# DLRM forward pass: 64 embedding rows of every second block fetched by SyncE, one row at a time

### What does this kernel compute?

```python
h = jax.nn.relu(dense_x @ bw1 + bb1)
x_bottom = jax.nn.relu(h @ bw2 + bb2)
field_idx = jnp.arange(NUM_SPARSE)[None, :]
sparse_embs = emb_tables[field_idx, sparse_x]
combined = jnp.concatenate([x_bottom[:, None, :], sparse_embs], axis=1)
interactions = jnp.einsum('bfd,bgd->bfg', combined, combined)
rows, cols = np.triu_indices(N_FIELDS, k=1)
x_int = interactions[:, rows, cols]
x_final = jnp.concatenate([x_bottom, x_int], axis=-1)
t = jax.nn.relu(x_final @ tw1 + tb1)
t = jax.nn.relu(t @ tw2 + tb2)
logits = t @ tw3 + tb3
return jax.nn.sigmoid(logits)
```

### Which lines change?

Of each odd block (the second of a pair) the 13th gather takes only its first 64 rows. The other 64 rows are fetched by SP's queue, one DMA of 512 bytes per row, with the byte offset in a register. VectorE works out all 1024 byte offsets at the start, on one partition, from an input that holds these indices; SP loads 16 offsets into 16 registers at a time. The 13th tile of odd blocks gets a buffer of its own, `direct`, with two halves that odd blocks use in turn. After each 64 rows SP waits until all have landed. The loops of GpSimd and TensorE now take two pairs per turn.

```diff
+            sp.dma_start(direct_sb[:], direct_index).then_inc(s_direct_in, 16)
...
+            def sixteen_rows(i, half, g, reuse):
+
+                with ExitStack() as held:
+                    at_regs = [held.enter_context(sp.register(f"direct_at{half}_{reuse}_{g + k}")) for k in range(LOAD)]
+                    sp.load(at_regs, direct_at[:, bass.ds(i * HALF + g, LOAD)])
+                    for k in range(LOAD):
+                        at = sp.snap(at_regs[k], donate=True, min_val=0, max_val=(FIELDS * VOCAB - 1) * ROW_BYTES)
+                        sp.dma_start(direct[HALF + g + k:HALF + g + k + 1, half, :].bitcast(U8),
+                                     table_bytes[bass.ds(at, ROW_BYTES)].rearrange("(a n) -> a n", a=1)
+                                     ).then_inc(s_direct, 16)
+
+            def direct_rows(i, half, reuse):
+
+                if reuse:
+                    sp.wait_ge(s_trans, NT * 2 * (i - 1))
+                    sp.nop(nofuse=True)
+                for g in range(0, HALF, LOAD):
+                    sixteen_rows(i, half, g, reuse)
+                sp.wait_ge(s_direct, 16 * HALF * (i + 1))
+                sp.nop(nofuse=True)
+
+            sp.wait_ge(s_direct_at, 1)
+            direct_rows(0, 0, False)
+            direct_rows(1, 1, False)
+            with sp.Fori(1, PAIRS // 2) as u:
+                direct_rows(2 * u, 0, True)
+                direct_rows(2 * u + 1, 1, True)
...
-                for k in range(GATHERS):
+                for k in range(GATHERS - par):
                     nc.gpsimd.indirect_dma_start(
                         gathered[:, par, k, :], None, table,
                         bass.IndirectOffsetOnAxis(rows[:, par, k:k + 1], 0)).then_inc(s_gather[par][k], 16)
+                if par == 1:
+
+                    nc.gpsimd.indirect_dma_start(
+                        direct[0:HALF, half, :], None, table,
+                        bass.IndirectOffsetOnAxis(rows[0:HALF, par, GATHERS - 1:], 0)).then_inc(s_gather[par][-1], 16)
...
+            def direct_addresses():
+
+                dve.wait_ge(s_direct_in, 16)
+                idx = direct_sb[:, PAIRS * HALF:]
+                nc.vector.tensor_scalar(direct_wrap[:], idx, 0.0, float(VOCAB), ALU.is_lt,
+                                        ALU.mult).then_inc(s_direct_math, 1)
...
+                    to = t_bank[c % 2][:, (k - k0) * P:(k - k0 + 1) * P]
+                    pe.wait_ge(s_gather[par][k], 16 * (2 * turn + 1 + odd))
+                    tile = gathered[:, par, k, :]
+                    if (par, k) == (1, GATHERS - 1):
+                        pe.wait_ge(s_direct, 16 * HALF * (2 * turn + 1 + odd))
+                        tile = direct[:, int(odd), :]
+                    last = nc.tensor.transpose(to, tile, ident[:])
```

More of the change, by code:

```diff
@@ L8 @@
 U32 = mybir.dt.uint32
+U8 = mybir.dt.uint8
 ALU = mybir.AluOpType
@@ L17, with dlrm_kernel @@
 BANK = 512
-def dlrm_kernel(nc, xT, index, emb, bw1, bb1, bw2, bb2, tw1, tb1, tw2, tb2, tw3, tb3, out):
+ROW_BYTES = 4 * P
+LOAD = 16
+HALF = P // 2
+def dlrm_kernel(nc, xT, index, direct_index, emb, bw1, bb1, bw2, bb2, tw1, tb1, tw2, tb2, tw3, tb3, out):
     DENSE, SAMPLES = xT.shape
@@ L43, in dlrm_kernel @@
     PAIRS = BLOCKS // 2
+    TURNS = PAIRS // 2
     RUN = -(-FIELDS // QUADS)
@@ L111, in dlrm_kernel @@
         gathered = sb("gathered", [P, 2, GATHERS, EMB])
+        direct_sb = sb("direct_sb", [1, 2 * PAIRS * HALF], I32)
+        direct_wrap = sb("direct_wrap", [1, PAIRS * HALF])
+        direct_low = sb("direct_low", [1, PAIRS * HALF])
+        direct_bytes = sb("direct_bytes", [1, PAIRS * HALF])
+        direct_at = sb("direct_at", [1, PAIRS * HALF], I32)
+        direct = sb("direct", [P, 2, EMB])
         vecs = sb("vecs", [P, 2, BLOCK, QUAD])
@@ L145, in dlrm_kernel @@
         s_gather = [[sem(f"s_gather{p}_{k}") for k in range(GATHERS)] for p in range(2)]
+        s_direct_in = sem("s_direct_in")
+        s_direct_math = sem("s_direct_math")
+        s_direct_at = sem("s_direct_at")
+        s_direct = sem("s_direct")
         s_trans = sem("s_trans")
@@ L161, in dlrm_kernel @@
         table = emb.rearrange("f v d -> (f v) d")
+        table_bytes = emb.rearrange("f v d -> (f v d)").bitcast(U8)
         out_row = out.rearrange("(a s) o -> a (s o)", a=1)
@@ L225, in _, with gather_block @@
                                     pattern=[[-1, P]], channel_multiplier=1).then_inc(s_ident, 1)
-            def gather_block(b, par, reuse):
+            def gather_block(b, par, reuse, half=0):
                 pool.wait_ge(s_rows, b + 1)
@@ L235, in gather_block @@
                         bass.IndirectOffsetOnAxis(rows[:, par, k:k + 1], 0)).then_inc(s_gather[par][k], 16)
+                if par == 1:
+                    nc.gpsimd.indirect_dma_start(
+                        direct[0:HALF, half, :], None, table,
+                        bass.IndirectOffsetOnAxis(rows[0:HALF, par, GATHERS - 1:], 0)).then_inc(s_gather[par][-1], 16)
             gather_block(0, 0, False)
[L238 to L241, removed]
+            gather_block(1, 1, False, 0)
+            gather_block(2, 0, True)
+            gather_block(3, 1, True, 1)
+            with pool.Fori(1, TURNS) as t:
+                gather_block(4 * t, 0, True)
+                gather_block(4 * t + 1, 1, True, 0)
+                gather_block(4 * t + 2, 0, True)
+                gather_block(4 * t + 3, 1, True, 1)
         @block.scalar
@@ L320, in table_rows @@
                                                in1=index_sb[:, 0:GATHERS], op0=ALU.max, op1=ALU.add).then_inc(s_rows, 1)
+            def direct_addresses():
[3 more added lines that the diff above has]
+                                        ALU.mult).then_inc(s_direct_math, 1)
+                dve.wait_ge(s_direct_math, 1)
+                nc.vector.scalar_tensor_tensor(out=direct_low[:], in0=idx, scalar=float(VOCAB - 1),
+                                               in1=direct_wrap[:], op0=ALU.min, op1=ALU.add).then_inc(s_direct_math, 1)
+                dve.wait_ge(s_direct_math, 2)
+                nc.vector.tensor_scalar(direct_bytes[:], direct_low[:], 0.0, float(ROW_BYTES), ALU.max,
+                                        ALU.mult).then_inc(s_direct_math, 1)
+                dve.wait_ge(s_direct_math, 3)
+                nc.vector.tensor_tensor(out=direct_at[:], in0=direct_bytes[:], in1=direct_sb[:, 0:PAIRS * HALF],
+                                        op=ALU.add).then_inc(s_direct_at, 1)
             def hidden_relu(i):
@@ L384, in _ @@
             nc.vector.memset(tw1_pair[:], 0.0).then_inc(s_pair_zero, 1)
+            direct_addresses()
             dve.wait_ge(s_dots_zero, 1)
@@ L409, in bottom_layer, with transposes @@
                 last.then_inc(s_bot_sum, 1)
-            def transposes(b, par, c, turn, first):
+            def transposes(b, par, c, turn, odd, first):
                 if c >= 2:
@@ L419, in transposes @@
                 for k in range(k0, k1):
-                    pe.wait_ge(s_gather[par][k], 16 * (turn + 1))
-                    last = nc.tensor.transpose(t_bank[c % 2][:, (k - k0) * P:(k - k0 + 1) * P],
-                                               gathered[:, par, k, :], ident[:])
+                    to = t_bank[c % 2][:, (k - k0) * P:(k - k0 + 1) * P]
[5 more added lines that the diff above has]
+                    last = nc.tensor.transpose(to, tile, ident[:])
                 last.then_inc(s_trans, 1)
@@ L466, in layer3, with pair @@
                                  start=True, stop=True).then_inc(s_top3_sum, 1)
-            def pair(i, first=False, second=False, last=False):
-                transposes(2 * i, 0, 0, i, first)
+            def pair(turn, odd, first=False, second=False, last=False):
+                i = 2 * turn + odd
+                transposes(2 * i, 0, 0, turn, odd, first)
                 if not first:
@@ L473, in pair @@
                     products(2 * i - 1, 1, 4, first)
-                transposes(2 * i, 0, 1, i, first)
+                transposes(2 * i, 0, 1, turn, odd, first)
                 if not first:
@@ L477, in pair @@
                 bottom_layer(i)
-                transposes(2 * i, 0, 2, i, first)
+                transposes(2 * i, 0, 2, turn, odd, first)
                 if not first:
@@ L482, in pair @@
                 products(2 * i, 0, 1, first)
-                transposes(2 * i, 0, 3, i, first)
+                transposes(2 * i, 0, 3, turn, odd, first)
                 if not first:
@@ L486, in pair @@
                 products(2 * i, 0, 2, first)
-                transposes(2 * i + 1, 1, 0, i, False)
+                transposes(2 * i + 1, 1, 0, turn, odd, False)
                 products(2 * i, 0, 3, first)
@@ L495, in pair @@
                     for c in range(1, NT):
-                        transposes(2 * i + 1, 1, c, i, False)
+                        transposes(2 * i + 1, 1, c, turn, odd, False)
                         products(2 * i + 1, 1, c, False)
```

(12 more changed lines are left out.)

### Where does the old version spend its time?

One profiled execution on the slowest core, in us unless ns is written; L12 is line 12 of the kernel. 1 busy time (PEld: TensorE's weight loads), 2 busy tenths in 40 slices (PEclk: granted clock), 3 DMA queues, 4 the chain that ended last, 5 costly groups with the idle time before them and its releaser, 6 DMA issues.

```text
span 542.9 us, 8674 instructions
## 1 busy us (share of the span) xinstructions
PE 393.2 (72%) x1888; PEld 313.4 (58%) x1888; DVE 289.5 (53%) x1461; ACT 325.4 (60%) x1618; POOL 397.2 (73%) x423
## 2 busy tenths in 40 slices
PE   1667769686787777868687777786768776787756
PEld 1556557564665656647575656665557564665554
DVE  3264755546475454755546474454755546475443
ACT  1365765647666464765647576565766647576563
POOL 7777777777777777777777777777777777777750
PEclk9975857567576765768566685757757576576855
DMA  3211111111111111112111111111111111111110
GB/s 79 84 53 52 53 56 53 54 53 51 51 53 53 53 53 53 49 53 53 53 53 53 51 50 53 53 53 53 53 50 51 53 53 53 53 53 49 53 46 0
DMA packets 15172, 28.51 MB, mean 53 GB/s; under 512 B 7836, under 2 KB 8365, under 8 KB 15138
## 3 DMA queue, kind: packets, MB, share of 16 engines
q0 software_dynamic: 13312, 27.29, 17.9%
q1 hardware_dynamic: 1850, 1.11, 0.8%
HBM read 28.01 MB, written 0.01 MB: 52 GB/s over the span
## 4 chain that ended last, share of the span: by engine, by line
POOL 61%; issue 28%; ACT 3%; DMA 3%; PE 3%; DVE 1%; POOLq 0%
POOL gathered L233 61%; DMA gathered<-in_emb,rows 3%; ACT dots L257 3%; PE p_bank L438 2%; DVE dots L350 1%; PE top_bank L452 1%; ACT vecs L249 1%; PE t_bank L421 0%; DMA index_sb<-in_index 0%; DVE wrap L314 0%; POOLq L239 0%; PE top_bank L460 0%; PE top_bank L465 0%; ACT prob L262 0%; DVE clipped L316 0%
## 5 line engine op out<-in xcount | busy, mean ns | idle before, releaser
L233 POOL DMA_INDIRECT gathered<-in_emb,rows x416 | 393.7, 946 | 127.2 <-issue 126.3
L350 DVE COPY dots<-p_bank 26x28 f32<-26x28 f32 (+3 forms) x1280 | 240.8, 188 | 140.2 <-PE p_bank L438 122.3
L257 ACT COPY dots<-p_bank 26x28 f32<-26x28 f32 (+3 forms) x1280 | 243.3, 190 | 67.1 <-PE p_bank L438 51.7
L421 PE MATMUL t_bank<-ident,gathered 128*128 128x128 f32 x416 | 148.1, 394 | 133.0 <-DMA gathered<-in_emb,rows 131.6
L438 PE MATMUL p_bank<-vecs 128*128 128x104 f32 x1024 | 192.7, 352 | 6.8 <-ACT vecs L249 4.5
L421 PEld LDWEIGHTS t_bank<-ident,gathered 128*128 128x128 f32 x416 | 73.9, 185 | 194.8 <-DMA gathered<-in_emb,rows 189.6
L438 PEld LDWEIGHTS p_bank<-vecs 128*128 128x128 f32 x1024 | 175.1, 259 | 16.7 <-issue 8.4
L249 ACT COPY vecs<-t_bank 128x494 f32<-128x494 f32 (+3 forms) x320 | 76.7, 304 | 135.9 <-PE t_bank L421 134.7
L452 PE MATMUL top_bank<-dots,tw_pair 128*128 128x128 f32 x224 | 49.5, 412 | 1.4 <-ACT dots L257 1.4
L452 PEld LDWEIGHTS top_bank<-dots,tw_pair 128*128 128x128 f32 x224 | 48.6, 326 | 1.7 <-DVE dots L350 1.7
L337 DVE TENSOR_SCALAR top<-top_bank,tb_sb 128x128 f32<-128x128 f32 x16 | 5.6, 351 | 73.8 <-PE top_bank L452 73.8
(11 more groups left out here) (20 smaller groups left out, 37.2 us busy)
## 6 DMA issues: line engine op xcount, KB each, us to landing
gathered<-in_emb,rows POOLq DMA_INDIRECT x416, 2.5
tw_pair<-tw_tri SPq DMA_DIRECT2D x3, 91.0 KB
index_sb<-in_index SPq DMA_DIRECT2D x1, 195.0 KB, 2.6
bw_sb<-in_bw SPq DMA_DIRECT2D x1, 128.0 KB
xT_sb<-in_xT SPq DMA_DIRECT2D x1, 104.0 KB
tw_pair<-tw_tri SPq DMA_DIRECT2D x1, 65.0 KB
tw_dense<-in_tw SPq DMA_DIRECT2D x1, 64.0 KB
bb_sb<-in_bb SPq DMA_DIRECT2D x3, 0.5 KB
```

Source lines behind the costliest of these rows:

```text
L233: nc.gpsimd.indirect_dma_start(gathered[:, par, k, :], None, table, bass.IndirectOffsetOnAxis(rows[:, par, k:k + 1], 0)).then_inc(s_gather ...
L257: last = nc.scalar.copy(to, at)
L350: last = nc.vector.tensor_copy(to, at)
L421: last = nc.tensor.transpose(t_bank[c % 2][:, (k - k0) * P:(k - k0 + 1) * P], gathered[:, par, k, :], ident[:])
```

### How long did it take before?

| | before |
|---|---|
| time, median of 3 runs | 543.92 us |
| span of the profiled execution | 542.9 us |
| PE busy | 393.2 us (72%) |
| DVE busy | 289.5 us (53%) |
| ACT busy | 325.4 us (60%) |
| POOL busy | 397.2 us (73%), 423 instructions |
| DMA packets | 15172, 28.51 MB, mean 53 GB/s |

### Faster or slower?

Change in run time: +0.25%.

| | before | after |
|---|---|---|
| median of 9 runs | 544.14 us (543.51 to 545.05) | 545.49 us (544.52 to 546.35) |
| span of the profiled execution | 542.9 us | 542.7 us |
| POOL busy | 397.2 us | 397.4 us |
| PE busy | 393.2 us | 380.9 us |
| DVE busy | 289.5 us | 292.6 us |

The changed kernel takes 1.0025 of the time before, with a 95% interval of 1.0016 to 1.0035: 1.35 us more. TensorE's lower busy time goes with a higher granted clock in that execution, 0.70 of full speed against 0.67.

What follows compares the result with a forecast made beforehand. GpSimd was taken as the bound: 416 gathers at a 1.25 us period make 520 of the 543 us. Sixteen shortened gathers saving 0.25 us each give 4 us, with the other work expected hidden: 540.0 us, range 535 to 592.

Steps and rivals of the forecast that it cites:

- strongest way to the other side: SP's register-addressed transfers cost 0.5 us or more each; 64 rows take 36 us, SP sets the pace, ending near 610 us.
- fall into the start, where VectorE is not the limit: At the kernel's start: the four new VectorE operations on one partition were given no cost.
- 0.25 us for a gather of 64 rows: GpSimd's 16 shortened gathers: each estimated to save 0.25 us, 4 us in all.
- half of a bound: Shortened gathers: bound of 0.47 us each, 7.6 us in all, if cost goes by row alone; half was taken.
- within 0.2%: Outcome class for the changed kernel's time, chance 0.15, beside faster 0.47 and slower 0.38.
- the 0.30 us of issue: GpSimd's issue time ahead of each of the 416 gathers, claimed to stay when 16 are shortened.
- just holds: SP's 64 rows per 32.5 us block pair: 18.8 us of transfers plus landing leave about 11 us, 0.17 per row.
- this is made up: Block 1, wanted near 38 us: first 64 rows may come some microseconds late, while GpSimd runs on into block 2.

### Why was the prediction wrong?

The forecast was 540.0 us in a range of 535 to 592, with 4 us gained; measured were 545.49 us against 544.14, 1.35 us lost. The time lies in the range, but on the other side of the kernel before. The range's upper end follows from no sum of the prediction; its strongest way to the other side led to 610 us, outside it.

**What decided it.** Four VectorE operations over 1024 elements on one partition, which work out the byte offsets, stretch two gathers on GpSimd at 9 and 12 us, from 0.95 us to 1.93 and 1.64. Added alone to the kernel before, they cost 1.59 us (544.94 against 543.35). With the shorter gathers put in as well, but none of SyncE's (SP's) rows, it took 544.45 us, 0.49 us less. 543.3 + 1.6 - 0.5 is 544.4, and the changed kernel took 544.63 beside a kernel before at 543.30; the last 0.2 us come with SP's rows.

**The step that failed: that the four new VectorE operations cost nothing, because they "fall into the start, where VectorE is not the limit".** VectorE had indeed nothing urgent to do. But GpSimd, which is the limit from the first gather to the last, works at its gathers at the same time, and the operations reached it all the same. In the four traces with these operations the first of them, `direct_wrap`, ended at 9.91, 9.98, 10.01 and 10.13 us, and the gather beside it at 10.73, 10.79, 10.83 and 10.95, each time 0.81 or 0.82 us later. With the same work cut into operations of 0.10 to 0.17 us on 64 partitions, no gather was stretched; that changed the length and the number of partitions together, so which of the two counts was not tried apart.

Which resource the two engines share was not tried apart either. The rows fit in part a lock that is held for a whole operation: `direct_wrap` does an element in 0.61 ns (0.62 us for 1024), the last one, `direct_at`, with two inputs in SBUF, in 1.18 ns, and a gather ended 0.82 us after each. The second of these gathers began while `direct_at` ran. The first does not fit by its recorded start: it was 0.50 us under way when `direct_wrap` began, with 0.45 us of its usual time left, and still it ended 0.82 us after that operation. The next gather was 0.16 us under way when the third operation, `direct_bytes`, began, and took 0.97 us. And a `direct_wrap` of 0.10 us on 64 partitions, which also began inside a gather (at 9.28, the gather at 8.86), held nothing: that gather took 0.94 us. So when such a hold begins stays open.

The Trainium skill, in "SBUF — State Buffer", section "Who interferes with whom", states a rule of this kind: a VectorE operation in a mode that uses two ports for one tensor shuts GpSimd out for its whole length, one with two SBUF inputs does so against a GpSimd instruction that reads SBUF, and whichever comes first goes first. The traces here agree in part, with 1.93 and 1.64 us for the gathers that met operations that may be of these two kinds. They do not show the order: the gather of 1.93 us has the earlier start of the two, and was held all the same. That a gather of this kind counts as a reader of SBUF, and `direct_wrap` as an operation in such a mode, is an interpretation.

**The term that was mis-sized: 0.25 us for a gather of 64 rows.** It was half of a bound, with no row behind it. A 64-row gather takes 0.903 us against 0.946: 0.043 us, a sixth. With every gather of the kernel cut to 64 rows, the time fell by 16.7 us, 0.040 us for each of 416, so even a gain from the whole kernel's rows would be small. Sixteen of them could bring 0.7 us at the most, less than half of what the operations at the start cost. With 0.043 us in place of 0.25 the forecast would have been "within 0.2%" before any other cost was seen.

The Trainium skill says in "DMA: Bandwidth & Descriptors", section "Anatomy of one DMA — SWDGE (gpsimd) path", that many descriptors can be generated before their cost shows. The trace agrees, with 0.043 us for 64 more rows beside 0.90 us that stay.

**What held.** GpSimd bounds the kernel, and the 0.30 us of issue stayed. SP keeps pace: 29.1 us for 64 rows with loads and landing, where the prediction had 32.5 us to offer and expected that this "just holds". The other way that it named, SP as the pace of the kernel at 0.5 us a row and some 610 us in all, was not taken: from one row's issue to the next SP takes 0.32 us.

**What held by luck.** The prediction said that SP's first 64 rows may come some microseconds late and that this is made up. TensorE waited 8.5 us in block 1, and GpSimd did run on through block 2. But its next block needs row numbers that VectorE works out only after block 1's products, and they came 0.25 us before they were needed. In the version with the offsets worked out in short operations, SP started 2.9 us later, mainly because of one more DMA to wait for, and GpSimd was 1.68 us ahead, because no gather was stretched. The same wait became a stall of 4.46 us, and the kernel took 547.59 us. So the two costs of the start hide each other: the stretched gathers give SP's late rows time. With the stretch taken away and SP's rows where they were, the stall would be 1.68 - 0.25 = 1.43 us and the kernel only 0.25 us faster than the changed kernel; this is an estimate from the two times before, and no run shows it.

**What stays open.** How the VectorE operations hold a gather is not shown, only that they do. The 16 shorter gathers brought 0.49 us between two versions, where their own durations say 0.69, and SP's rows cost about 0.2 us; differences of this size are not settled by these runs. A version in which SP's first rows come in time and no gather is stretched was not reached; by the terms above it would stand 0.3 us under the kernel before (-0.5 + 0.2), which is an estimate. The nearest to it, with short operations and with the interaction weights loaded from ScalarE's queue, took 543.78 us with a stall of 0.62 us; less the stall, 543.16 is 0.14 us under the 543.30 of the kernel before beside it.

### What carries over to other kernels?

An engine's idle time is free only if nothing it does there reaches the engine that is the limit. If GpSimd issues gathers back to back, look at every long VectorE operation beside them, and cut it into short ones over many partitions. Before a gather is made shorter, ask how much of it goes by the row: here 128 rows cost hardly more than 64, so what would pay is fewer gathers, each of which takes 1.25 us with its issue. And when a start is made later, follow the deadline through every engine that hands on the result, not only to the first that waits.

### What was not expected of the hardware?

- A gather of 128 rows by GpSimd takes 0.946 us and one of 64 rows 0.903, each with 0.30 us of issue before it.
- Two gathers beside VectorE operations of 0.62 and 1.21 us on a single partition ended 0.81 to 0.83 us after those operations, in each of four traces; beside a memset of 0.81 us on 128 partitions a gather took its usual 0.95 us.
- SP issues a one-row DMA with its address from a register in 0.225 us, plus 0.03 us for a move. In 29.1 us per 64 rows the loads of 16 offsets into registers take 4 times 1.14 us. From one row's issue to the next are 0.32 us, where the 26 static transfers, which are of other sizes, have 0.293; the loads of the registers add 0.07 us a row (1.14 us for 16).

```profile
L224 SPq MOVE direct<-in_emb x1024: 29/29/38, 23.8 to 489.7; - x171
L224 SPq DMA_DIRECT2D direct<-in_emb x1024: 224/225/307, 23.9 to 489.7; - x171
```
